# A three-layer decoder block on one core: pairs of batches, convolution by TensorE, experts on sorted token tiles

### What does this kernel compute?

```python
proj = x @ W_in.T                      # 256 of z, 384 of xBC, 2 of dt
xBC  = silu(conv1d_causal(xBC, conv_w, 4 taps, depthwise) + conv_b)
dt   = softplus(dt_raw + dt_bias);  A = -exp(A_log)
y    = ssd_scan(x_ssm, dt, A, B_ssm, C_ssm)          # 2 heads of 128, state 64
x    = layernorm(x + ((y + x_ssm * D_skip) * silu(z)) @ W_out.T)

q, k, v = x @ Wq.T + bq, ctx @ Wk.T + bk, ctx @ Wv.T + bv
x = layernorm(x + softmax(q @ k.T / sqrt(8)) @ v @ Wo.T + bo)

top_w, top_e = top_k(softmax(x @ router_w.T), 2)     # 2 of 8 experts for each token
c = sum(one_hot(top_e, 8) * (top_w / sum(top_w)))
for e in range(8):                                   # FFN of 256
    out += (silu(x @ w1[e].T) * (x @ v1[e].T)) @ w2[e] * c[:, e]
x = layernorm(x + out)
```

### What does the change do?

The four batches are worked as two pairs. `first_half(p)` (Mamba) and `second_half(p)` (attention) go through both batches of a pair step by step, with a second set of buffers and of PSUM banks (`B[0]`, `B[1]`); no expert work lies in them. The convolution is done by the projection: weights multiplied by the taps ahead, and four shifted products that add up in PSUM. In the scores a head uses its 32 rows of the array. The experts are computed on tiles of 128 tokens that chose the same expert: each token's row is scattered twice to DRAM, at a place found from ranks that are counted by TensorE. Two rounds (two batches each) of at most 23 tiles are read back, run through their expert, scattered to one row per token and choice, and read back by token. The second round's router and scatter lie among the first round's tiles. All 46 tiles are run, empty ones too.

```diff
+ROUNDS, PER = 2, 2
+TILES = 2 * PER * L // P + E - 1          # 23
+ALL = ROUNDS * TILES                      # 46
+XG, XS, YS = 6, 4, 4
...
             # VectorE, setup: projection weights times taps
+                for i in ORDER:
+                    cols = win[:, WX + i * P:WX + (i + 1) * P]
+                    dve.tensor_tensor(wc32[:, i * 512:(i + 1) * 512]..., over(cols, TAPS), wcb[...], ALU.mult)
-                dve.scalar_tensor_tensor(acc ... raw ... cwh ...)      # 9 per batch
...
             # TensorE
+            def project_x(b):
+                for n, i in enumerate(ORDER):
...
+                    o = B[b % 2][i]
+                    for k in reversed(range(TAPS)):
+                        s = TAPS - 1 - k
+                        pe.matmul(o[:, :], wcH[:, i, k, :], row(xfH, b, s), start=(s == 0), stop=False)
+                        pe.matmul(o[:, :], wcH[:, i, k, :], row(xfL, b, s), start=False, stop=False)
+                        mm = pe.matmul(o[:, :], wcL[:, i, k, :], row(xfH, b, s), start=False, stop=(k == 0))
+                    mm.then_inc(*signal("projx", b))
...
+            def scores(b, g, js):
+                for j in js:
+                    rows = slice(32 * j, 32 * j + 32)
+                    pe.matmul(B[q][j % 2][0:S, :], kc[rows, b, g, :], qst[q][rows, g, :], start=True, stop=False)
+                for j in js:
+                    pe.matmul(B[q][j % 2][0:S, :], sel[rows, h:h + 1].to_broadcast([32, S]), mt[q][rows, :],
+                              start=False, stop=True).then_inc(*signal("ksc", b))
...
+            for p in range(2):
+                first_half(p)
+                second_half(p)
+            def turn(n):
+                pe.wait_ge(loaded[n % XG], 16 * (n // XG + 1))
...
+                pe.transpose(XT[n % 2][:, 0:P], xg[:, n % XG, 0:D], ident).then_inc(mo["xT"], 1)
+            def up(n):
+                at = bass.ds(pe.value_load(tcol[0:1, r, i:i + 1], ...), FC * P)
...
+                pe.matmul(o, xgH[:, n % XS, :], w1H[:, :, at], start=True, stop=False)
+                pe.matmul(o, xgH[:, n % XS, :], w1L[:, :, at], start=False, stop=False)
+                pe.wait_ge(mo["xL"], n + 1)
+                pe.matmul(o, xgL[:, n % XS, :], w1H[:, :, at], start=False, stop=True).then_inc(mo["ab"], 1)
+            def hidden(n):
+                pe.wait_ge(mo["h"], n + 1)
...
+                for f in range(FC):
+                    mm = pe.transpose(HT[:, f * P:(f + 1) * P], gh[:, n % 2, f * P:(f + 1) * P], ident)
+                mm.then_inc(mo["hT"], 1)
+            def down(n):
+                at = pe.value_load(tcol[0:1, r, i:i + 1], ...)
+                pe.wait_ge(mo["hC"], n + 1)
...
+                for f in range(FC):
+                    mm = pe.matmul(YB[:, 0:D], gt[:, n % 2, f * P:(f + 1) * P], w2f[:, bass.ds(at + f * D, D)], ...)
+                mm.then_inc(mo["y"], 1)
+            turn(0)
+            for n in range(ALL + 2):
...
+                if n + 1 < ALL:
+                    turn(n + 1)
+                if n < ALL:
+                    up(n)
+                if 1 <= n <= ALL:
+                    hidden(n - 1)
+                if n >= 2:
+                    down(n - 2)
+                if n == AT_OUT:                      # 3
+                    attention_out(2)
+                    attention_out(3)
...
+                if n == AT_RANKS:                    # 13
+                    ranks(2)
+                    ranks(3)
...
             # ScalarE, per tile
+                act.activation(xgH[:, n % XS, :], XT[n % 2][:, 0:P], ACT.Copy).then_inc(mo["xH"], 1)
+                act.activation(gu[:, n % 2, :], AB[n % 2][:, 0:FC * P], ACT.Tanh).then_inc(mo["tanh"], 1)
+                act.copy(gt[:, n % 2, :], HT[:, 0:FC * P]).then_inc(mo["hC"], 1)
+                act.copy(yo[:, n % YS, :], YB[:, 0:D]).then_inc(mo["yo"], 1)
             # VectorE, per tile: low part, address, two operations of 128x256
...
             # GpSimd
+            def dispatch(m):
+                for k in range(2):
+                    for t in range(NT):
+                        pool.indirect_dma_start(out=xe[r], out_offset=..., in_=xrow[:, m, t, :], ...).then_inc(sent[m], 16)
+            for n in range(ALL):
+                if n >= 3:
+                    send(n - 3)                      # one indirect DMA of 128 rows of yo to yd
+                if n == AT_RANKS + 3:
+                    dispatch(2)
+                    dispatch(3)
...
             # SP
+            def load_tile(n):
+                if i == 0:
+                    sp.wait_ge(plan, PLAN * (r + 1))
+                    sp.wait_ge(filled[r], 16 * (E + 1))
+                    for b in range(PER * r, PER * r + PER):
+                        sp.wait_ge(sent[b], 16 * 2 * NT)
...
+                sp.dma_start(xg[:, n % XG, :], xe[r][bass.ds(at, P), :]).then_inc(loaded[n % XG], 16)
+            bring_back(2)
+            bring_back(3)
```

More of the change, by code:

```diff
@@ L179, in decoder_kernel @@
[L179 to L190, removed]
@@ new lines, in decoder_kernel @@
+        smax = two("smax", [P, NT, HA])
+        smH = two("smH", [P, NT, HA], F32R)
+        lg = two("lg", [P, 6, NT, E])
+        lmx = two("lmx", [P, 4, NT])
+        top = two("top", [P, NT, 8])
+        topi = two("topi", [P, NT, 8], U32)
+        topf = two("topf", [P, NT, 8])
+        msum = two("msum", [P, E])
+        rk = two("rk", [P, 2, NT, E])
+        rr = two("rr", [P, 2 * NT])
+        pos = two("pos", [P, 2 * NT], U32)
+        acc = [a[:, 0:NC, :] for a in xa]
+        xs = [a[:, NC:2 * NC, :] for a in xa]
@@ new lines, in decoder_kernel @@
+        sent = [sem(f"sent{b}") for b in range(NB)]
+        filled = [sem(f"filled{r}") for r in range(ROUNDS)]
+        loaded = [sem(f"loaded{i}") for i in range(XG)]
+        scattered = [sem(f"scattered{i}") for i in range(YS)]
+        back = [sem(f"back{b}") for b in range(NB)]
+        stored = sem("stored")
+        in_setup = dict(
+            act="xH wH wH wH zH aexp dt_exp kinH kinH kinH end_exp total key32 key32 key32 key32 xH moeH moeH",
+            dve="wprod wprod wprod xL wL wL wL dt_x dt_neg taps zL plan0 plan0 plan0 " + "log1p " * (LOG_TERMS + 6)
+                + "dt dta dta cs end_d kinL kinL kinL " + "keyH keyS key_in " * G + "val_in xL moeL moeL",
+            pe="dt_p cs_p end_p key_p key_p key_p key_p val_p",
+            pool="pad pad half zero zero zero zero sel ids",
+        )
@@ L283, in _, with bring_back @@
+            y_rows = yd.rearrange("(b t p k) d -> p b t (k d)", k=2, t=NT, p=P)
+            def bring_back(b):
+                n = TILES * (b // PER + 1)
+                for i in range(YS):
+                    sp.wait_ge(scattered[i], 16 * len(range(i, n, YS)))
+                sp.dma_start(y01(b), y_rows[:, b, :, :]).then_inc(back[b], 16)
             load_tokens(0)
+            load_tokens(1)
             lower_c(0)
-            with sp.Fori(1, NB) as b:
-                load_tokens(b)
-                lower_c(b)
-                store(b - 1)
-                total = sp.to_reg(16 * b)
-                sp.wait_ge(ld_c, 32)
-                sp.wait_ge(stored, total)
@@ L293, in _ @@
-            store(NB - 1)
+            lower_c(1)
+            ready(sp, "key_in", G)
+            sp.dma_start(w2f, w1).then_inc(ld_w1, 16)
+            load_tokens(2)
+            load_tokens(3)
+            lower_c(2)
+            lower_c(3)
+            ready(sp, "moeL", 1)
+            sp.dma_start(w2f, v1).then_inc(ld_w1, 16)
+            ready(sp, "moeL", 2)
+            sp.dma_start(w2s[:, :, :], w2).then_inc(ld_w2, 16)
+            clear_ends(0)
+            reach(sp, "pv", 2, G)
+            for n in range(TILES):
+                load_tile(n)
@@ L294, in _ @@
+            clear_ends(1)
+            for n in range(TILES, ALL):
+                load_tile(n)
+                if n == TILES + 8:
+                    bring_back(0)
+                    bring_back(1)
+            bring_back(2)
+            bring_back(3)
+            for b in range(NB):
+                sp.wait_ge(fin["norm"], NT * (b + 1))
+                sp.dma_start(out[:, b, :, :], x2(b)).then_inc(stored, 16)
             sp.wait_ge(stored, 16 * NB)
@@ new lines, in queries @@
+            def queries(b):
+                q = b % 2
+                reach(pe, "x1h", b, 1)
+                reach(pe, "x1l", b, 1)
+                for g in range(G):
+                    if g == 3:
+                        if b < 2:
+                            ready(pe, "val_in", 1)
+                        else:
+                            reach(pe, "lgv", b - 2, 16)
+                            if b == 3:
+                                pe.wait_ge(plan, 2)
+                    split3(B[q][QB[g]][:, :], wqH[:, g * P:(g + 1) * P], wqL[:, g * P:(g + 1) * P],
+                           x1H[q], x1L[q], signal("qdot", b))
@@ new lines, in token_scores @@
+            def token_scores(b, t):
+                q = b % 2
```

(335 more changed lines are left out.)

1670 lines of the change are left out of this document (814 added, 856 removed).

### What does the profiler show before the change?

How to read it: one execution, slowest core, us unless ns; L and a number is a source line. 1 busy time by engine, 2 the same in 40 slices (tenths; PEclk the granted TensorE clock), 3 DMA queues, 4 the chain that set the end, 5 groups by cost and what they waited for, 6 DMA issues and landing times.

```text
span 438.4 us, 6397 instructions
## 1 busy us (share of the span) xinstructions
PE 356.0 (81%) x1984; PEld 267.0 (61%) x1984; DVE 288.0 (66%) x654; ACT 200.8 (46%) x467; POOL 103.4 (24%) x124
## 2 busy tenths in 40 slices
PE   3656565898698999995999999949999999399981
PEld 2546543346587777554877786438877773178871
DVE  1862789248898874398698943886989632656552
ACT  4725630478214556773136365772154554024451
POOL 5004161002504121316023122152041222102223
PEclk9756965699699999996799999995999999759997
DMA  8700000000000000010000000100000000000000
GB/s 265 295 12 3 24 0 0 1 0 12 3 1 1 2 0 1 24 36 0 0 0 0 0 0 0 53 7 0 0 0 0 0 0 24 0 2 0 2 0 24
DMA packets 3880, 8.69 MB, mean 20 GB/s; under 512 B 715, under 2 KB 1432, under 8 KB 3480
## 3 DMA queue, kind: packets, MB, share of 16 engines
q1 hardware_dynamic: 3864, 8.49, 5.6%
HBM read 6.92 MB, written 1.05 MB: 18 GB/s over the span
## 4 chain that ended last, share of the span: by engine, by line
PE 44%; DVE 31%; issue 10%; ACT 8%; POOL 4%; DMA 1%; DVEq 1%; POOLq 0%; ACTq 0%; SPq 0%
PE moe_y L369 9%; DVE smax L1075 6%; PE moe L353 5%; PE moe L357 5%; PE moe L354 5%; DVE res L957 3%; PE front L442 3%; DVE acc L962 3%; PE front L511 3%; DVE rsum L1097 2%; DVE stage L930 2%; PE front L443 2%; PE front L452 2%; DVE qst L1064 2%; POOL rstd L1250 2%
## 5 line engine op out<-in xcount | busy, mean ns | idle before, releaser
L1228 POOL TENSOR_TENSOR res<-stage,res 128x512 f32<-128x512 f32 x32 | 40.9, 1279 | 136.4 <-ACT stage L663 136.4
L369 PEld LDWEIGHTS moe_y<-w2s,stage 128*128 128x128 f32 x512 | 65.4, 191 | 11.2 <-ACT stage L663 7.3
L669 ACT ACTIVATE stage<-moe 128x512 f32<-128x512 f32 x64 | 38.5, 602 | 72.9 <-PE moe L357 71.6
L930 DVE SCALAR_TENSOR_TENSOR stage<-stage,moe 128x512 f32<-128x512 f32 x64 | 43.8, 684 | 40.9 <-ACT stage L669 40.5
L369 PE MATMUL moe_y<-w2s,stage 128*128 128x128 f32 x512 | 68.1, 277 | 1.6 <-ACT stage L663 1.5
L353 PE MATMUL moe<-x2H,w1H 128*128 128x512 f32 x128 | 56.9, 445 | 1.0 <-ACT x2H L684 0.7
L663 ACT ACTIVATE stage<-moe_y,lg 128x128 f32<-128x128 f32 x128 | 36.6, 369 | 42.2 <-PE moe_y L369 32.3
L357 PE MATMUL moe<-x2L,w1H 128*128 128x512 f32 x128 | 53.0, 414 | 0.1
L354 PE MATMUL moe<-x2H,w1L 128*128 128x512 f32 x128 | 53.0, 414 | 0.0
L935 DVE TENSOR_TENSOR stage<-stage,moe 128x512 f32<-128x512 f32 x64 | 44.0, 688 | 9.2 <-DVE stage L930 6.9
L706 ACT ACTIVATE pr<-front 77x512 f32<-77x512 f32 x64 | 34.9, 594 | 13.3 <-PE front L443 13.1
(11 more groups left out here) (188 smaller groups left out, 608.1 us busy)
## 6 DMA issues: line engine op xcount, KB each, us to landing
stage<-w SPq DMA_DIRECT2D x1, 1024.0 KB, 7.6
stage<-v SPq DMA_DIRECT2D x1, 1024.0 KB, 9.6
w2s<-w SPq DMA_DIRECT2D x1, 1024.0 KB, 11.6
xt<-x_tok SPq DMA_DIRECT2D x4, 256.0 KB, 3.1
out<-res SPq DMA_DIRECT2D x4, 256.0 KB, 2.5
xf<-x_feat SPq DMA_DIRECT2D x1, 768.0 KB, 6.1
pr<-xs SPq DMA_DIRECT2D x4, 128.0 KB, 2.2
gz<-w_in SPq DMA_DIRECT2D x1, 321.0 KB, 3.1
```

The lines of the kernel that those rows point to most:

```text
L369: mm = pe.matmul(Y[:, t * D:(t + 1) * D], mt_h[:, u % 3, t * P:(t + 1) * P], w2s[:, u, :], start=(u % FC == 0 and t == 0), stop=(u % FC == ...
L669: act.activation(mt_u[:, u % 2, :], M[2 * u % 3][:, :], ACT.Tanh).then_inc(done["tanh_m"], 1)
L930: dve.scalar_tensor_tensor(mt_u[:, u % 2, :], mt_u[:, u % 2, :], 1.0, a[:, :], ALU.add, ALU.mult).then_inc(done["moe_u"], 1)
L1228: pool.tensor_tensor(res[2][:, :, :], ye[:, e % 2, :].rearrange("p (t d) -> p t d", t=NT), res[1 if e == 0 else 2][:, :, :], ALU.add).then ...
```

### What were the times without the change?

| | |
|---|---|
| median of 3 runs | 441.74 us |
| the profiled execution, its own time | 440.22 us |
| its span in the profile | 438.4 us |
| granted TensorE clock, mean | 0.876 |
| busy share: PE, PEld, DVE, ACT, POOL | 81%, 61%, 66%, 46%, 24% |
| chain that ended last: PE, DVE, issue, ACT, POOL | 44%, 31%, 10%, 8%, 4% |

### Did it help?

Run time went up by 11.9%.

The changed kernel takes 494.36 us (median of 10 runs, 491.52 to 497.59) where the kernel before took 441.79 us beside it: the ratio is 1.119, with an interval of 1.114 to 1.124. It is 52.6 us slower; 412 us, faster, was forecast.

What follows compares the result with a forecast made beforehand. TensorE was taken to bound the kernel before, its period filled by experts in the front's waits. Two pairs 262 us, tiles 124, turn 8 and way back 18 summed to 412 us, range 370 to 460 us.

Steps and rivals of the forecast that it cites:

- The fronts now run without experts, and the tiles come after them: Mamba and attention stages: the cover by expert work is lost; first pair ends at 141 us, second 121 us later.
- 1.25 times a single batch for a pair: Mamba and attention: two batches step by step share waits but double engine work; estimated 50 and 57 us, first pair.
- The attention of a pair, 57 and 55 us: From queries to last values: 57 us for the first pair, 55 us for the second, against 43.9 us for one batch.
- The second, which has no setup: Second pair's Mamba and attention: 44 and 55 us, below the first pair's 50 and 57 us, for want of setup.
- Loads and the projection of a pair with four taps, 12 and 22 us: Start of a pair: loads and weights 12 us; 72 projection matmuls at an estimated 0.3 us take 22 us.
- VectorE's 24.9 us of taps: Convolution: the change removes 24.9 us of taps from VectorE and adds 27 matmuls a batch.
- A tile of 2.7 us, 124 us for 46: Expert tiles: ScalarE 1.7 us, TensorE about 2 us, with handovers 2.7 us a tile, 124 us for 46.
- The turn between the rounds, about 8 us: Between the tile rounds: 16 scatters in GpSimd's queue before the second round can be loaded cost about 8 us.
- The way back, 18 us: End of the kernel: last scatter, the way back, the sums, norm and store take 18 us.
- The other side, tiles of 3.7 us and a turn of 20 us: Tiles and rounds' turn: handovers and addresses read by TensorE stretch them, giving 470 us; chance of slower 0.26.

### Why was the prediction wrong?

The changed kernel took 494.4 us against 441.8 us before, and 412 us was forecast. The main cause of the loss is that the change took the expert work out from under the Mamba and attention stages. There it had filled TensorE's waits and kept its clock up. In the kernel before, with 14 of the 16 expert halves of each covered batch moved behind the first half of the next batch's attention and nothing else changed, the time rose by 53 us, to 496.4 us, as much as the whole change costs.

The smaller amount of arithmetic bought no shorter stage. In the changed kernel the tiles stand alone for 150 us (319 to 469 us); the 64 expert halves, at the 2.33 us that each takes alone, are 149 us. Working two batches step by step bought nothing either, by an estimate: a period of the kernel before without its cover, 112.9 us, less the 14 moved halves at 2.33 us, is 80 us for one batch, and the second pair's projection, Mamba layer and attention took 159 us (23.6, 59.3 and 76.3 us) for two; with the scores over all 128 rows, told below, they took 143 us. TensorE's busy time, 356 us before, is 370 us after with 284 matmuls fewer, while its mean granted clock fell from 0.876 to 0.728.

That all 52.6 us are this one cause is not shown: the cover was priced in the kernel before, and the changed kernel was not given its cover back. That the two numbers agree so closely is in part chance, for in the changed kernel other parts weigh as much. They were priced one by one: 24 us for the narrow scores (products over 32 rows, two side by side, in place of 128 rows), 20 us for the taps on TensorE, 8 us for the scatters and 7 us for the work in the second pair's way, each below. The last three were measured on top of the first; that they add up was not tried.

Point by point:

- **"The fronts now run without experts, and the tiles come after them."** Right, and the decisive fact, but the sum gave it too small a price. It said 1.25 times a single batch for a pair and used 50 and 57 us, which are 1.27 and 1.30 times. From the last projection to the queries the first pair took 52 us (50 forecast) and the second 59 us (44 forecast).
- **The attention of a pair, 57 and 55 us.** This is the step that failed most: it took 71 and 76 us, 35 us of the 79 us by which the profiled span missed the forecast. The sum took the attention's length from a single batch of the kernel before, which ran at a granted clock of 1.00 in its last 15 us (86 to 101 us). It did not ask what the narrow score products would do to the clock. In the two stretches of scores and values TensorE was 100% busy for 41.3 and 44.7 us at a granted clock of 0.50. With the scores over all 128 rows again, one at a time, and nothing else changed, the clock there was 0.92 and 0.90, the stretches took 30.5 and 31.2 us, and the kernel 470.6 us, 24 us less. The two attentions were then 59.4 and 62.9 us long, the first close to its forecast.
- **"The second, which has no setup."** Wrong, by 15 us. The second pair's chain carries the first pair's output, norm, router, ranks and layout, and the preparation of the experts' first-layer weights. VectorE was busy for 45.6 us of its 59.3 us there, against 29.8 us of 52.4 us in the first pair. With the weights' low parts, most of the layout and one weight copy taken out of its way the kernel was about 7 us faster, give or take 4.5 us; what holds the rest stays open.
- **Loads and the projection of a pair with four taps, 12 and 22 us.** Nearly right in sum: 36.4 us for the first pair, of which the projection took 19 us, and 23.6 us for the second pair's projection, its wait for the attention included. But VectorE's 24.9 us of taps were named as removed without a word on how much of the 24.9 us had ever been on the path. With three of the four taps left out of the products the kernel was 20 us faster, so the convolution on TensorE stood mostly in the open. What it cost on VectorE before was not tried.
- **A tile of 2.7 us, 124 us for 46.** Once it ran evenly a tile was cheaper, 2.26 us from output to output. The stage was dearer by 18 us, 150 us with the turn where 132 us were forecast. The first output came 15 us after the attention's end, since VectorE's divisions stood ahead of the tiles, and most steps with a router, a norm or a sum in them took 4 to 6 us.
- **The turn between the rounds, about 8 us.** The size came true, though no row stood behind it: with the scores over all 128 rows, the kernel was 7.6 us faster without the 16 scatters, give or take 5 us.
- **The way back, 18 us.** It took 21.7 us.
- **The other side, tiles of 3.7 us and a turn of 20 us.** The sign was right and the mechanism was not: even tiles took 2.26 us, and the longest step at the turn 12 us. The two rivals that came true, the clock in the attention and the second pair's chain, were not named.

The clock gate: the Trainium skill, in "TensorE: Matmul & The Clock Gate", section "Part 1: The HAM clock gate", says that the throttled state is the default and that activity releases it, set by how busy TensorE has been. Here 41.3 us of TensorE at 100% busy did not release it; the same stretch with full-row scores, as busy, ran at 0.92. So in these two kernels the busy share, which counts a matmul of 32 rows like one of 128, did not tell which clock was granted.

### What carries over to other kernels?

Work that is laid into another stage's waits costs less than its own length, and taking it away from there saves less. Before you shrink it, price the cover (the waits that it fills) by moving it out unchanged: here that alone was 53 us. When a change makes matmuls narrower, read the granted clock of the stretch as well as the number of matmuls that stand one behind the other: here the scores, two side by side at half clock, took as long as one at a time at full clock (4.3 against 4.1 us), and the values beside them, which were not touched, took twice as long.

### What did the runs show of the hardware?

- With products over 32 rows, two side by side, and products of 77 rows by 32 columns TensorE stayed at 0.50 of its clock (1.2 of its 2.4 GHz) through two stretches of 41.3 and 44.7 us, busy throughout. Values of the same shape beside scores over 128 rows ran at about full clock: eight in 0.86 us instead of 1.71 us. The projection's products over 128 rows that came next started at half clock, 0.43 us apart, and later stood 0.23 us apart, as the timeline of the changed kernel shows (start us, length us):

```profile
168.17 0.63 PE L471 MATMUL q<-xfH,w1H 128*128 128x512 f32 x1
168.60 0.60 PE L469 MATMUL q<-xfH,w1H 128*128 128x512 f32 x1
169.03 0.41 PE L470 MATMUL q<-xfL,w1H 128*128 128x512 f32 x1
169.28 0.40 PE L471 MATMUL q<-xfH,w1H 128*128 128x512 f32 x1
169.51 0.39 PE L469 MATMUL q<-xfH,w1H 128*128 128x512 f32 x1
```

- An indirect scatter of 128 rows occupies GpSimd for 0.96 us, and the next one starts 1.26 us after it; 16 of them lasted 20 us, and leaving them out gave back 7.6 us, give or take 5 us.
- Weight addresses that TensorE reads from memory for each tile did not show as a bound: tiles with two such reads each followed each other every 2.26 us in the even stretches.
